# A graph network's second-layer experts: output bias added by VectorE from a copy on all partitions instead of by one-row TensorE products

### What is the reference?

```python
def _L1_ffn_ref(h, gate_w, gate_b, w1, b1, w2, b2):
    ...
    C = max(1, math.ceil(CAPACITY_FACTOR * T / E))
    ...
    buf = jnp.zeros((E, C, D), dtype=h.dtype).at[idx, pos_safe].set(x, mode='drop')
    hmid = jax.nn.relu(jnp.einsum('ecd,edf->ecf', buf, w1) + b1[:, None, :])
    ybuf = jnp.einsum('ecf,efd->ecd', hmid, w2) + b2[:, None, :]
    pos_g = jnp.minimum(pos, C - 1)
    y_tok = ybuf[idx, pos_g] * (prb * kept)[:, None]
    ...
x = x + _L1_ffn_ref(_layernorm(x, axis=-1)[None], ...)[0]
```

### What does the change do?

The bias of an expert is loaded to all 128 partitions instead of one, by a DMA that reads the same DRAM row for each of them. The one-row products go, and the first full product of a tile opens its sum. VectorE's two copies become additions of the bias.

```diff
-        b21 = lng[0:1, 0:2, :]
+        b21 = lng[:, 0:2, :]
...
-                        sp.dma_start(b21[:, s, :], a["b2"][bass.ds(e, 1), :]).then_inc(f_in[s], 16)
+                        sp.dma_start(b21[:, s, :], a["b2"][bass.ds(e, 1), :].to_broadcast([P, D])).then_inc(f_in[s], 16)
...
-                            v.tensor_copy(y1.rearrange("p s f -> p (s f)")[:, 0:(ST - 1) * D], ps[:, 6 * B:6 * B + (ST - 1) * D])
-                            v.tensor_copy(y1[0:STAIL, ST - 1, :], ps[0:STAIL, 6 * B + (ST - 1) * D:8 * B]).then_inc(S["f_y_written"], 1)
+                            v.tensor_tensor(y1[:, 0:ST - 1, :], ps[:, 6 * B:6 * B + (ST - 1) * D].rearrange("p (t f) -> p t f", f=D),
+                                            b21[:, s, :].unsqueeze(1).to_broadcast([P, ST - 1, D]), ALU.add)
+                            v.tensor_tensor(y1[0:STAIL, ST - 1, :], ps[0:STAIL, 6 * B + (ST - 1) * D:8 * B], b21[0:STAIL, s, :], ALU.add).then_inc(S["f_y_written"], 1)
...
-                            mm(o_, ones[0:1, 0:rws], b21[0:1, s, :], start=True, stop=False)
                             for m in range(MT):
-                                i = mm(o_, h1[:, m, t * P:t * P + rws], w21[:, s, m, :], start=False, stop=m == MT - 1)
+                                i = mm(o_, h1[:, m, t * P:t * P + rws], w21[:, s, m, :], start=m == 0, stop=m == MT - 1)
```

### What did one profiled run look like?

How to read it: one execution, slowest core, us unless ns; L and a number is a source line. 1 busy time by engine, 2 the same in 40 slices (tenths; PEclk the granted TensorE clock), 3 DMA queues, 4 the chain that set the end, 5 groups by cost and what they waited for, 6 DMA issues and landing times.

```text
span 1887.6 us, 22989 instructions
## 1 busy us (share of the span) xinstructions
PE 1361.6 (72%) x5694; PEld 1056.3 (56%) x5695; DVE 730.0 (39%) x1645; ACT 376.7 (20%) x586; POOL 918.1 (49%) x913
## 2 busy tenths in 40 slices
PE   4777878888796762484187878777997817999960
PEld 3656667667675551473155556556775714565640
DVE  7964445445443373012312225555542420000006
ACT  3423322312200050122322110000001501212113
POOL 2137777777777403103577777777772041000014
PEclk8889998989898855676588888988998857999985
DMA  8523333333433201684433443333331022313113
GB/s 296 206 79 114 106 103 111 98 112 98 127 100 103 67 1 45 194 274 150 142 118 117 128 131 114 114 114 100 99 100 43 1 96 76 132 66 131 66 40 118
DMA packets 106572, 209.11 MB, mean 111 GB/s; under 512 B 18273, under 2 KB 68735, under 8 KB 105500
## 3 DMA queue, kind: packets, MB, share of 16 engines
q0 software_dynamic: 42432, 115.47, 21.1%
q1 hardware_dynamic: 64092, 93.10, 14.6%
HBM read 163.21 MB, written 45.74 MB: 111 GB/s over the span
## 4 chain that ended last, share of the span: by engine, by line
PE 34%; POOL 29%; issue 14%; DVE 11%; DMA 3%; ACT 3%; SPq 2%; POOLq 2%; DVEq 1%; ACTq 0%
POOL ring L501 24%; PE ps L1362 8%; PE ps L1544 6%; PE ps L1533 5%; PE ps L1344 2%; POOL slots L523 2%; DVE Wk L973 2%; PE ps L1478 2%; DVE m L970 2%; PE ps L1277 2%; POOL acc L532 1%; PE ps L1245 1%; POOLq L483 1%; PE ps L1458 1%; POOL ring L532 1%
## 5 line engine op out<-in xcount | busy, mean ns | idle before, releaser
L501 POOL DMA_INDIRECT ring<-table,src x784 | 789.2, 1007 | 253.0 <-issue 250.4
L1362 PE MATMUL ps<-ring,oh 128*128 x2336 | 580.4, 410 | 130.6 <-DVE oh L904 87.6
L1362 PEld LDWEIGHTS ps<-ring,oh 128*128 128x128 f32 x2336 | 473.1, 206 | 232.4 <-issue 154.1
L904 DVE TENSOR_TENSOR oh<-iota,dst 128x512 f32 x292 | 198.0, 692 | 435.3 <-PE ps L1362 339.4
L532 POOL DMA_INDIRECT acc<-yslots,gidx x25 | 31.1, 1242 | 274.7 <-DMA yslots<-Wk 267.4
L523 POOL DMA_INDIRECT slots<-acc,sidx x50 | 50.2, 1005 | 201.9 <-DVEq L1203 97.3
L1544 PE MATMUL ps<-ring,acc 128*128 128x256 f32 (+1 forms) x512 | 118.9, 385 | 0.0
L1220 DVE COPY Wk<-ps 128x768 f32<-128x768 f32 x8 | 7.7, 958 | 286.5 <-PE ps L1544 286.5
L1533 PE MATMUL ps<-xT,ring 128*128 128x489 f32 x256 | 109.0, 585 | 1.5 <-ACT xT L768 1.5
L1544 PEld LDWEIGHTS ps<-ring,acc 128*128 128x128 f32 (+1 forms) x512 | 92.3, 185 | 24.4 <-issue 10.8
L1245 PE MATMUL ps<-ident,XN 128*128 128x128 f32 x200 | 36.1, 347 | 92.1 <-ACT XN L577 60.5
(11 more groups left out here) (283 smaller groups left out, 1697.4 us busy)
## 6 DMA issues: line engine op xcount, KB each, us to landing
ring<-w_dram SPq DMA_DIRECT2D x16, 1024.0 KB
ring<-table,src POOLq DMA_INDIRECT x784, 2.8
slots<-acc SPq DMA_DIRECT2D x4, 1792.0 KB, 8.0
xT<-xnT_d SPq DMA_DIRECT2D x10, 640.0 KB
ring<-ew_dram SPq DMA_DIRECT2D x32, 192.5 KB, 2.7
acc<-ew_dram SPq DMA_DIRECT2D x24, 192.5 KB, 2.8
xnT_d<-xT SPq DMA_DIRECT2D x7, 640.0 KB, 3.7
slots<-acc SPq DMA_DIRECT2D x4, 1024.0 KB, 10.6
```

The source lines that it names most:

```text
L501: gp.indirect_dma_start(ring4[:, g % R, j, 0:D], None, table[L], bass.IndirectOffsetOnAxis(ap=src[:, t:t + 1], axis=0)).then_inc(slot_in[g ...
L904: v.tensor_tensor(oh[:, GH * h:GH * (h + 1), :], iota[:, bass.ds(w128, P)].unsqueeze(1).to_broadcast([P, GH, P]), dst[:, bass.ds(g4 + GH * ...
L1362: i = mm(ps[:, bass.ds(((n + n0) % 2) * B + 6 * B, AP_)], oh[:, j, :], ring[:, bass.ds((g % R) * (GT * AP_) + j * AP_, AP_)], start=j == 0 ...
```

### What were the times without the change?

| | before |
|---|---|
| median of three runs (lowest to highest) | 1887.45 us (1885.47 to 1888.49) |
| profiled execution | 1889.39 us, span 1887.6 us |
| TensorE busy over the span | 1361.6 us (72%) |
| VectorE, ScalarE, GpSimd busy | 730.0, 376.7, 918.1 us |
| 1600 to 1830 us, most of the eight experts: TensorE busy | 222.86 of 230 us, granted clock 1.00 |
| the same stretch: VectorE, ScalarE busy | 10.32, 43.35 us |
| the same stretch: busy share of the DMA engines | 0.26 |

### Did it help?

Change in run time: -1.3%.

The changed kernel takes 1862.59 us (median of four runs, 1859.94 to 1865.08), against 1887.43 us for the kernel before (1885.47 to 1888.49). The ratio is 0.9869, 95% interval 0.9852 to 0.9886: 24.8 us less, where 17.5 us had been forecast. The profiled execution took 1861.61 us, its span is 1859.8 us.

A forecast was written before the change was run, and what follows sets the result against it. TensorE's products were taken to bound the second layer's expert stage. 1887.45 us less 20.2 us for the removed one-row products plus 2.7 us for the grown bias loads gave 1870 us, range 1866 to 1877 us.

The forecast's parts named there:

- The bound: Second layer's eight experts, last stage but one: TensorE sets the pace, the chain of waits running almost wholly through its products.
- the price of a one-row product: Opening each expert's four output tiles: 0.62 us, 0.67 us for an expert's first; all 32 go, 20.2 us off.
- VectorE's addition: Moving sums out of PSUM: adding the bias to 768 elements costs about 0.9 to 1.0 us, against 0.96 us for copying.
- What the load gives back: Experts' bias loads, 128 KB more each: 0.5 us for at most seven experts, up to 3.5 us, put at 2.7 us.
- The danger named for the other side: 128 bias rows read from one address: loads 3.2 us beyond margin lose 22.4 us, ending at 1890 us; slower had chance 0.03.

### Why the time fell further than predicted

The main cause is the removal of the 32 one-row products, as predicted, but each of them was worth 0.76 us and not 0.62 us. The last expert's outputs took 17.25 us before and 14.20 us after; 3.05 us for each of eight experts is 24.4 us, and the stage, the stretch of the experts behind the first hidden features, did fall by 24.2 us (238.20 to 213.98). The time fell by 24.8 us, to 1862.59 us. Forecast were 1870 us, 1866 to 1877 us: 20.2 us off for the products and 2.7 us back for the load. Both sizes erred to the same side, by 4.2 and 2.4 us. With the load alone put right the forecast would have been 1867.6 us, inside its range; with the products alone, 1865.8 us, just below it.

**The bound was read rightly.** TensorE sets the pace of this stage (before, 222.86 us busy of the 230 us from 1600 us on at a granted clock of 1.00, that is 2.4 GHz), and what was taken from it came off the end.

**The term that was mis-sized is the price of a one-row product.** The prediction took for it the piece that it has in the chain of waits, 0.62 us (0.67 us for an expert's first), and left the sixteen full products behind it at 3.65 us: 20.2 us in all. But those 3.65 us held a part of its price. In the changed kernel sixteen full products take 3.51 us (14.05 us for 64): 0.14 us less, and 0.62 + 0.14 = 0.76 us. Putting the products back, with the grown load kept, brought the 3.05 us an expert back. Making each put-back product 128 rows deep, with the same columns and the same sum, cost only 1.73 us an expert over the changed kernel, 0.43 us each: that is the plain price of one more product here. The other 0.33 us is the change of depth, from 128 rows to one and back. In the trace the weight load sits idle 0.33 us ahead of the one-row product and 0.33 us ahead of the full one behind it, and load and product start together. Around the 128-row product there is no such gap: its weights load 0.2 us ahead of it, behind the product that runs. Two one-row products behind each other, which halves the changes of depth, cost 2.31 us an expert instead of 3.05 us. So of the 24.4 us, 8 x 1.73 = 13.8 us are the products' own passes and 10.6 us the changes of depth.

The Trainium skill, "TensorE: Matmul & The Clock Gate", section "Why this matters for your kernels", has a single product of depth 32 take the same time as one of depth 128. The records of single products come close to that at depth 1 (median 0.41 us, and 0.38 us for a full one), but in the stream the one-row product cost 0.76 us against 0.43 us for the deep one, and there the measurement decides.

**VectorE's addition was read rightly.** About 0.9 to 1.0 us had been expected for 768 elements; it took 0.958 us, and the copy before 0.958 us.

**What the load gives back was put too high.** The prediction gave it 2.7 us: 0.5 us for each of up to seven loads that TensorE would wait for. The load did grow, and TensorE did wait more often: 1.3 us in three waits, against 0.3 us in one, so a wait was about as long as expected. But there were fewer of them. At most six could be late, since the second expert's load is issued at 1565.8 us before the change, some 20 us before it is needed. With the load back at one row and the bias left out the stage was 0.3 us shorter, 213.66 us, in one execution of each. With the one-row products put back and the grown load kept the stage was 1.5 us longer than before, 239.67 against 238.20 us, with 2.5 us of waits. So the load costs about 0.3 us in the changed kernel and 1.5 us beside the one-row products. In both cases the stage grew by less than the waits did (1.1 and 2.2 us). A likely reason, read from the waits and not tried by itself, is that a wait for a load covers a wait of about 0.3 us for ScalarE's last hidden features that otherwise follows the turned rows: in the kernel without any bias that wait shows six times (2.7 us, of which 1.2 us at the last expert), and in the changed kernel twice (1.5 us). The danger named for the other side, 128 reads of one address that hold each load back by microseconds, wasn't seen. The three loads that the chain shows after the change took 10.0, 10.2 and 10.6 us, and all 18 grown loads in the chains of the four kernels that have them 10.0 to 10.8 us; the two small ones that chains show took 10.1 us (before) and 10.3 us (without any bias). Each time it is the rows, issued behind the bias, that land last; after the change the bias lands 7.5 us after its own issue (median of eight).

With the measured terms the sum is 1887.4 - 24.4 + 0.3 = 1863.3 us; measured were 1862.59 us. The 2.1 us ahead of the experts and the 1.8 us behind them by which the two profiled executions also differ don't belong to the change: the same code started its experts anywhere from 1566.29 to 1572.42 us in the six traces. Why a one-row product's weights, and those of the full product behind it, aren't loaded behind the running one stays open; the runs show the gap and its price, not its mechanism. Nor does every change of depth bring it: a 128-row product behind the last turned rows, which are 105 deep, loaded its weights without a gap. Depths between 1 and 105 weren't tried.

### What carries over to other kernels?

Price a small product in a stream of large ones by the whole repeating group with and without it, not by its own piece in the chain: a part of the price stands in the neighbour's row, and a gap in the weight load ahead of both is the sign of it. Where an extra product must stay, give it the depth of its neighbours (0.43 us here instead of 0.76 us) or put the small ones together (0.58 us in twos). Where VectorE moves the sums out of PSUM anyway, try the addition there: here it cost what the copy cost (958 ns each), and the operand on all partitions cost only what its load delayed.

### What did the runs show of the hardware?

- A change of depth between products, from 128 rows to one and back, cost 0.33 us on average in this stream at a granted clock of 1.00 (0.39 us between two tiles, 0.20 us at an expert's first product), and the weight load was idle for 0.33 us on either side. Around a 128-row product in the same place there was no such gap, and none in the step from 105 rows to 128.
- A weight load of one row by 128 columns took as long as one of 128 rows (medians of 0.181 and 0.190 us). The Trainium skill, "TensorE: Matmul & The Clock Gate", section "LDWEIGHTS (loading the stationary operand)", says that the columns set its time and not the depth; the trace agrees.
- Code that no kernel changed ended up to 6 us apart ahead of the experts (1566.29 to 1572.42 us in six executions), so effects of a few microseconds are better read from the stretch that holds them than from the time.
